# Contracting the g matmuls over 128 partitions instead of 64, with zeros in the lower half

### What is the reference?

```python
q = silu(x @ Wq.T); k = silu(x @ Wk.T); v = silu(x @ Wv.T)      # 16 heads of 16 features
r_q = norm(q, axis=-1);  r_k = norm(k, axis=-1)                 # over the 16 features of a head
q_dir = q / (r_q + 1e-6);  k_dir = k / (r_k + 1e-6)
scores = einsum(q_dir, k_dir) * (r_q * sq) * (r_k * sk)          # per head
out = softmax(causal(scores)) @ v
h = h + out @ Wo.T                                               # then layer norm and a feed-forward part
```

### What was edited?

`hcols` and `g_sb` get 128 partitions. The new rows 64 to 127 of the selecting matrix are zero in the input array; the new rows of `g_sb` are set to zero once, at the start, by a copy on VectorE. GpSimd's product writes rows 0 to 63 only. The matmul instructions in the text of `g` are the same, but now contract over 128 rows. The input `head_cols` is twice as large (512 KB instead of 256 KB) and is loaded once.

```diff
-        hcols = sb("hcols", [4 * HEADS, 4, 2 * P], F32R)
+        hcols = sb("hcols", [P, 4, 2 * P], F32R)
...
-        g_sb = sb("g_sb", [4 * HEADS, QCOLS], F32R)
+        g_sb = sb("g_sb", [P, QCOLS], F32R)
...
-        hcolsf = th[0:4 * HEADS, :, 0:2 * P]
+        hcolsf = th[:, :, 0:2 * P]
+        zerosf = cn[:, 1, 0:QCOLS]
...
             dve.memset(p1[:, :, PCOLS:], 0.0)
             dve.memset(p2[:, :, PCOLS:], 0.0)
+            dve.memset(zerosf, 0.0).then_inc(s_zero, 1)
...
             dve.tensor_copy(hcols[:, :, :], hcolsf)
+            dve.wait_ge(s_zero, 2)
+            dve.tensor_copy(g_sb[:, :], zerosf)
...
-                pool.tensor_tensor(g_sb[:, :], nwr, r2, ALU.mult).then_inc(s_rn, 1)
+                pool.tensor_tensor(g_sb[0:4 * HEADS, :], nwr, r2, ALU.mult).then_inc(s_rn, 1)
...
-    head_cols = np.zeros((4 * HEADS, 4, 2 * P), f)
+    head_cols = np.zeros((P, 4, 2 * P), f)
```

### Where does the old version spend its time?

The page is one execution under the profiler, slowest core; times in us unless marked ns, Lnnn a source line. Parts: engine busy times, 40 slices in busy tenths (PEclk is TensorE's granted clock), DMA queues, the critical chain, the costliest instruction groups (busy, mean ns, idle before and its releaser), DMA issues.

```text
span 2188.0 us, 54999 instructions
## 1 busy us (share of the span) xinstructions
PE 2040.8 (93%) x18304; PEld 1552.7 (71%) x18304; DVE 1802.4 (82%) x7360; ACT 1468.9 (67%) x4001; POOL 1032.1 (47%) x2374
## 2 busy tenths in 40 slices
PE   4789999999999999999999999999999999999886
PEld 3467777777777777777777777777777777777664
DVE  4577888888888888888888888888888888888863
ACT  2367666677766667776667776666777666677651
POOL 1434444455454545544445544444554545455421
PEclk7679999999999999999999999999999999999998
DMA  3211222112222212122211212221112222121200
GB/s 129 79 57 46 76 76 76 47 55 59 69 76 76 71 46 60 54 76 76 76 61 43 72 54 76 76 76 49 56 56 70 76 76 72 46 58 54 54 9 15
DMA packets 74504, 138.34 MB, mean 63 GB/s; under 512 B 14576, under 2 KB 65392, under 8 KB 70000
## 3 DMA queue, kind: packets, MB, share of 16 engines
q1 hardware_dynamic: 74224, 134.82, 20.8%
HBM read 43.20 MB, written 12.91 MB: 26 GB/s over the span
## 4 chain that ended last, share of the span: by engine, by line
PE 68%; DVE 17%; ACT 8%; issue 3%; POOL 2%; DMA 1%; SPq 0%; ACTq 0%; DVEq 0%; POOLq 0%
PE bankD L622 14%; PE bankD L440 8%; PE bankD L610 4%; PE bankD L611 3%; PE bankD L612 3%; PE bankT L554 3%; PE bankT L552 3%; DVE rr L915 3%; PE bankS L531 3%; DVE p L863 3%; PE bankD L484 3%; ACT nt L656 3%; PE bankD L595 2%; PE bankD L485 2%; PE bankD L486 2%
## 5 line engine op out<-in xcount | busy, mean ns | idle before, releaser
L745 ACT ACTIVATE p<-bankT 128x266 f16<-128x266 f32 x1024 | 396.6, 391 | 349.3 <-PE bankT L554 221.4
L863 DVE TENSOR_TENSOR p<-bankT,p 128x266 f16<-128x266 f32 x1024 | 426.7, 427 | 91.7 <-ACT bankT L748 85.3
L852 DVE CUSTOM_DVE_ANT_0 bankS<-bankS,rowmask 128x197 f32<-128x197 f32 x1024 | 409.1, 400 | 0.0
L748 ACT ACTIVATE bankT<-bankT 128x266 f32<-128x266 f32 x1024 | 382.1, 385 | 0.0
L622 PE MATMUL bankD<-hs,wproj 128*128 128x394 f32 x1024 | 376.3, 500 | 0.0
L848 DVE CUSTOM_DVE_ANT_0 bankS<-bankS,rowmask 69x69 f32<-69x69 f32 x1024 | 239.8, 234 | 113.7 <-PE bankS L531 113.4
L440 PE MATMUL bankD<-x_sb,wtok 128*128 128x392 f32 x768 | 289.1, 508 | 8.5 <-DMA btok<-b_tok 8.5
L994 POOL TENSOR_TENSOR part<-th,part 128x394 bf16<-128x394 f32 x128 | 119.7, 935 | 323.2 <-ACT part L727 323.2
L554 PE MATMUL bankT<-keymask,eyeb 128*128 128x197 bf16 x1024 | 255.8, 252 | 0.0
L552 PE MATMUL bankT<-qst,kst 99*128 99x197 bf16 x1024 | 255.1, 251 | 0.0
L531 PE MATMUL bankS<-kst,qst 96*128 96x197 bf16 x1024 | 246.5, 254 | 0.0
(11 more groups left out here) (130 smaller groups left out, 6357.7 us busy)
## 6 DMA issues: line engine op xcount, KB each, us to landing
qst<-part SPq DMA_DIRECT2D x192, 197.0 KB, 3.3
kst<-part SPq DMA_DIRECT2D x192, 197.0 KB, 3.1
x_sb<-x_t SPq DMA_DIRECT2D x32, 1176.0 KB, 5.3
out_t<-rr SPq DMA_DIRECT2D x32, 394.0 KB, 2.5
qst<-mp SPq DMA_DIRECT2D x192, 6.2 KB, 1.9
hs<-w_fc SPq DMA_DIRECT2D x1, 1024.0 KB, 9.9
wproj<-w_proj SPq DMA_DIRECT2D x1, 1024.0 KB, 11.8
wtok<-w_tok SPq DMA_DIRECT2D x1, 768.0 KB, 4.4
```

The source lines that it names most:

```text
L745: act.activation(p1[:, n % 2, 0:PCOLS], psum_of("st", n, p)[:, 0:PCOLS], ACT.Exp)
L748: act.activation(psum_of("st", n, p)[:, 0:PCOLS], psum_of("st", n, p)[:, 0:PCOLS], ACT.Exp).then_inc(s_p1, 1)
L852: dve.tensor_tensor_reduce(out=tail, in0=tail, in1=rowmask[:, TAIL:PCOLS], scale=1.0, scalar=2 * NEG, op0=ALU.add, op1=ALU.max, accum_out= ...
L863: dve.tensor_tensor(p2[:, n % 2, 0:PCOLS], psum_of("st", n, p)[:, 0:PCOLS], p1[:, n % 2, 0:PCOLS], ALU.subtract).then_inc(free_of("st", n, ...
```

### How fast was the old version?

| | |
|---|---|
| median of 3 runs | 2189.92 us (2188.03 to 2193.62) |
| the profiled execution, its own time | 2189.86 us |
| its span in the trace | 2188.0 us |
| mean granted TensorE clock | 0.971 of full |
| TensorE (PE) matmuls busy | 2040.8 us, 93% of the span |
| weight loads (PEld) busy | 1552.7 us, 71% |
| VectorE (DVE) busy | 1802.4 us, 82% |
| ScalarE (ACT) busy | 1468.9 us, 67% |
| GpSimd (POOL) busy | 1032.1 us, 47% |
| chain of work that ended last | PE 68%, DVE 17%, ACT 8%, issue 3%, POOL 2%, DMA 1% |
| idle time of PE before the g matmuls (L518) | 12.2 us, 9.5 of it on GpSimd in 3 waits |
| g matmuls, 128 of 198 and 128 of 196 columns | mean 364 ns and 283 ns |
| norm matmuls (L507), 256 of 198 columns | mean 274 ns |

### What was expected?

TensorE, 93% busy with 68% of the chain, was taken as the bound where the change acts. Of 38 us saved over 128 pairs, about 31 us come off and about 1 us is added at the start: 2160 us, range 2147 to 2176.

### Faster or slower?

New time over old: 0.9945, so faster.

The kernel after takes 2178.14 us (median of six runs, 2175.33 to 2179.15), against 2188.99 us for the kernel before in six runs on the same chips. The ratio is 0.9945, with a 95% interval from 0.9933 to 0.9958. The change is faster, by 11 us and not by the 30 us that were forecast, and the time lies just above the stated range.

A forecast was written before the change was run, and what follows sets the result against it.

The forecast's parts named there:

- the exchange of row counts: At g pairs on TensorE: weight loads are not hidden going from over 64 rows to 64 or back; 128 rows hide both.
- the price of a pair: Around each g pair on TensorE: 0.57 us falls to a norm pair's 0.27 us, saving 0.30 us for each of 128.
- the share that reaches the end: Of 38 us TensorE time saved, about 80%, 31 us, shortens the kernel; VectorE and ScalarE hold parts of the chain.
- The start: At the kernel's start: the larger constant and one more small copy may cost about 1 us.
- The strongest way to the other side: At g pairs: 128-row float32r loads outlast the hidden stretch and VectorE already paces the pairs; about 2192 us; slower: 0.03.

### Why was the prediction half right?

**Right: the exchange of row counts is what the g matmuls paid for.** The g matmuls spread one factor for each head over its features, in two matmuls (a g pair) for each of four chunks of 128 features, and this for each of 32 pairs of images. The prediction read from the weight loads that a load is not hidden where a 64-row matmul follows one of over 64 rows, nor on the way back. With 128 rows the load starts with the matmul ahead, and the way from the matmul ahead of a g pair to the one behind it fell from 0.57 us to 0.32 us. The Trainium skill, TensorEngine Tiling (Array Packing), section Key Properties, states a rule that fits: changing the tiling mode, not just the tile, drains TensorE. The trace agrees: with 64 rows it took 0.18 us going in, from the start of the matmul ahead, and with 128 rows 0.03 us; coming out it took 0.20 us and then 0.11 us, at chunks 0 and 2.

**A little off: the price of a pair.** The prediction took 0.30 us, since a norm pair (two matmuls that sum the squares over 128 rows, of nearly the same columns) took 0.27 us. It is 0.26 us. The two g matmuls start 0.176 us apart, those of a norm pair 0.136 us; a weight load of the g pair takes 190 ns in the median, one of the norm pair, with 64 columns instead of 128, 136 ns. In all that is 33 us of TensorE time on offer instead of 38 us, if all 128 pairs are counted alike. The pairs of chunk 3 had less to give: they started 0.14 us after the end of a ScalarE copy before the change as after it, so their way in was not set by the weight load.

**Wrong: the share that reaches the end.** This is the step that failed. The prediction let about 80% of the saved TensorE time arrive, because TensorE is busy for 93% of the span and holds 68% of the chain that ended last. In the steady part the distance from image pair to image pair fell from 64.11 us to 63.81 us: 0.30 us of 1.03 us arrive, 29%. The share depends on what stands behind each pair:

| g pair | saved at the pair | left in the end | what takes the rest |
|---|---|---|---|
| chunk 0 | 0.26 us | 0.26 us | nothing |
| chunk 1, on top of chunk 0 | 0.26 us | 0.04 us | the first product with v, 0.26 us after VectorE's remainder of the exponentials (read from the timeline, not tried) |
| chunks 2 and 3 | 0.52 us at most | 0.00 us | VectorE's q_hat, which frees the projection's bank, behind a spike comparison |

The main cause is the last line. Behind chunk 2 VectorE has no idle time, and its q_hat of chunk 2 (the operation that reads the bank of the g matmuls) begins only when a spike comparison is done, the first of those that count how many thresholds the feed-forward part exceeds. That is 0.97 us after the matmul ahead of chunk 2, before as after. The output projection takes the bank that q_hat frees, and starts 1.67 us after that matmul in both. So TensorE's saved time turned into waiting there, in front of chunk 3, whose bank a ScalarE copy frees (10.2 us in 29 waits, 0.4 us in one before; shorter ones are not listed). With chunks 2 and 3 alone at 128 rows the distance from image pair to image pair stayed at 64.11 us; with chunks 0 and 1 alone it fell to 63.82 us, as far as with all four (63.81 us). With the spike comparison cut to two columns, which leaves a threshold out of the count, the projection came 0.41 us sooner at 128 rows, 0.28 us sooner at 64 rows, and the change was worth 16 us (2180.04 to 2163.73 us) instead of 11 us. That ScalarE's wait comes first in the list of new waits misleads: with the comparison cut it was still 0.34 us long, and the projection moved all the same. It may be the next limit, though: the projection then stood 0.31 us behind the start of chunk 3, where a g pair takes 0.29 us at chunk 0.

The Trainium skill, TensorEngine Tiling (Array Packing), section PSUM Bottleneck, warns that a faster TensorE can leave the emptying of PSUM as the limit. It speaks of speedups from tiling; here the trace agrees at chunk 2, where 0.26 us less on TensorE moved VectorE's reading of its bank by nothing (0.97 us after the matmul ahead, before and after).

**How the 11 us come about.** Taken from the two traces (2188.0 us and 2176.5 us of span): the 28 image pairs from the fourth to the thirty-first give 28 x 0.30 = 8.4 us. Of that about 3 us are lost, nearly all in image pairs where the transposed scores of the second image wait for the transfer of the row maxima (8 of the 28 with 6.3 us of such waits, 6 with 4.3 us before), which leaves 5.3 us. The stretch ahead of the fourth image pair gives 5.0 us, the last image pair 1.3 us. Why the transfers were late more often was not tried. Over their whole traces the three kernels with chunks 0 and 1 at 128 rows had 8 to 10 such waits (9.5 to 11.5 us) and the three with these chunks at 64 rows 6 or 7 (8.2 to 8.5 us), which fits TensorE arriving earlier at transfers that do not move.

**The start.** The prediction set 1 us for the larger constant. VectorE's last constant is made at 20.1 us instead of 19.7 us. TensorE's first transposes, which now wait 1.9 us for it, still start at 20.3 us (20.4 us before), and the g matmuls of the first image pair start at 52.2 us instead of 51.8 us. So about 0.4 us were lost up to there, and no run shows where.

**The strongest way to the other side** had weight loads of 128 rows that do not fit into the hidden stretch, and VectorE pacing the image pairs so that nothing is gained. The loads fitted, as they start with the matmul ahead. VectorE's pacing was there, but it took the whole gain for half of the g pairs only.

### What carries over to other kernels?

In this kernel a pair of 64-row matmuls between matmuls of more rows kept its weight load, and that of the matmul behind it, from being hidden, and cost 0.26 us by that; rows of zeros took this away, with a start that was 0.4 us longer, once. Before such a saving is added up, go through the places one by one: look for what the next bank, tile or semaphore behind each place waits for, and whether the engine that frees it has idle time there. An engine that is 93% busy can still be the one that waits at the places that are relieved.

### What did the runs show of the hardware beside that?

The granted clock was not at its full level at the start: in the first 221 us before it was 0.78 of 2.4 GHz on average, in the first 217 us after 0.80 (stretch, length, busy us and instructions of PE, PEld, DVE, ACT and POOL, granted clock, DMA share, GB/s):

```profile
0.00:221.00 221.00, 164.53 (x1198) 123.62 (x1199) 140.35 (x565) 110.97 (x288) 81.87 (x189) 0.78 0.26 77
0.00:217.00 217.00, 158.01 (x1201) 121.26 (x1202) 140.90 (x569) 111.49 (x289) 82.69 (x190) 0.80 0.26 80
```

The records alternate there between 1.2 and 2.4 GHz; the last stretch at 1.2 GHz ended 174.8 us after the start before and 165.6 us after it in the kernel after. Up to the fourth image pair the stretches at 1.2 GHz sum to 95.6 us before and 88.7 us after. So part of the 5 us gained there may come from the clock and not from the g matmuls. The clock is not all of it: with only two of the four chunks at 128 rows the sum was 88.7 us too, and the stretch from the first matmul to the fourth image pair took 2.0 us (chunks 2 and 3) and 3.3 us (chunks 0 and 1) longer than with all four.
